# Causal mask of attention scores: added by VectorE in PSUM instead of by an identity matmul

### What is the reference?

```python
def attn(x, W_Q, W_K, W_V, W_O):          # x: layer-normed, [8, 2048, 2048]
    q = einsum('bsd,hed->bhse', x, W_Q)   # 16 heads, 128 each
    k = einsum('bsd,hed->bhse', x, W_K)
    v = einsum('bsd,hed->bhse', x, W_V)
    scores = einsum('bhse,bhme->bhsm', q, k) / sqrt(128)
    causal = triu(ones((2048, 2048), dtype=bool), k=1)
    scores = where(causal, -1e9, scores)
    z = einsum('bhsm,bhme->bhse', softmax(scores), v)
    return einsum('bhse,hde->bsd', z, W_O)
x = x + attn(layernorm(x), ...)
x = x + ffn(layernorm(x), A, B, Wr, br)
```

### Which lines change?

The identity matmul that added the mask to the diagonal block, as a second accumulation in PSUM, is left out. VectorE adds the same mask to the same 128 columns of PSUM in place, in front of the maximum of the chunk that holds the diagonal, and waits for its own addition before that maximum.

```diff
             def scores(seq):
...
                     elif n == 0:
                         pe.wait_ge(xT_ev, NT)
-                        pe.wait_ge(c_mask, 2)
...
                         mm = pe.matmul(sc[n % 3][:, o:o+k1-k0], qT[h % 2][:, tile*128:(tile+1)*128],
-                                       kT[h % 2][:, k0:k1], start=True, stop=(k1 < keys))
-                    if end == keys:
-                        o = keys - 128 - c * 1024
-                        mm = pe.matmul(sc[n % 3][:, o:o+128], idb[:], maskU[:], start=False, stop=True)
+                                       kT[h % 2][:, k0:k1], start=True, stop=True)
                     mm.then_inc(s_mm, 1)
...
+            def mask_diagonal(seq, n, o):
+                if seq == 0:
+                    dve.wait_ge(c_mask, 2)
+                block = sc[n % 3][:, o:o+128]
+                then_own(dve.tensor_tensor(block, block, maskU[:], op=ALU.add))
+
             def row_max(seq):
...
                     dve.wait_ge(s_mm, n + 1)
+                    mask_diagonal(seq, n, keys - 128)
+                    dve.wait_ge(dve_own, own[0])
                     dve.tensor_reduce(nmx[:, r:r+1], sc[n % 3][:, 0:keys], axis=AX.X, op=ALU.max,
                                       negate=True).then_inc(s_max, 1)
                 else:
                     for c in range(2):
                         n = chunk_id(seq, c)
                         dve.wait_ge(s_mm, n + 1)
+                        if c == 1:
+                            mask_diagonal(seq, n, keys - 1152)
+                            dve.wait_ge(dve_own, own[0])
                         then_own(dve.tensor_reduce(negm[:, r, c:c+1], sc[n % 3][:, 0:min(1024, keys - 1024 * c)],
```

### Where does the old version spend its time?

How to read it: one execution, slowest core, us unless ns; L and a number is a source line. 1 busy time by engine, 2 the same in 40 slices (tenths; PEclk the granted TensorE clock), 3 DMA queues, 4 the chain that set the end, 5 groups by cost and what they waited for, 6 DMA issues and landing times.

```text
span 1452.0 us, 25777 instructions; the slowest of 8 cores (1438.8 to 1452.0 us)
## 1 busy us (share of the span) xinstructions
PE 1315.2 (91%) x8256; PEld 764.9 (53%) x8256; DVE 759.8 (52%) x1600; ACT 572.2 (39%) x1217; POOL 265.0 (18%) x539
## 2 busy tenths in 40 slices
PE   3799999999999999999999999965658999999995
PEld 2564665665566566566566546543324444444442
DVE  4755546546555555655654666544533444455453
ACT  2444545545545554554554555543420111011010
POOL 2113111111111111211111111010121122222222
PEclk9999999999999999999999999997869999999998
DMA  8909979989989898897997998487695343443443
GB/s 203 311 24 136 127 101 128 126 106 124 115 104 134 113 121 109 126 122 101 137 118 107 125 131 127 87 153 109 136 173 149 88 119 115 130 144 104 116 117 102
DMA packets 375585, 182.09 MB, mean 125 GB/s; under 512 B 327328, under 2 KB 361632, under 8 KB 373280
## 3 DMA queue, kind: packets, MB, share of 16 engines
q1 hardware_dynamic: 322448, 96.51, 40.7%
q0 software_dynamic: 53008, 83.95, 33.7%
HBM read 121.70 MB, written 29.36 MB: 104 GB/s over the span
## 4 chain that ended last, share of the span: by engine, by line
PE 76%; DMA 10%; DVE 5%; issue 4%; ACT 3%; SPq 1%; POOL 0%; DVEq 0%; ACTq 0%; POOLq 0%
PE acc L352 25%; PE sc L407 15%; PE acc L341 13%; PE acc L389 7%; PE sc L372 7%; DMA pT<-pbig 6%; PE sc L425 4%; DVE negm L534 2%; ACT pbig L687 2%; DMA wvp<-wv 2%; PE acc L445 2%; PE sc L445 2%; DMA xst<-x 2%; DVE bst L510 1%; PE sc L376 1%
## 5 line engine op out<-in xcount | busy, mean ns | idle before, releaser
L352 PE MATMUL acc<-xnT,wqk 128*128 128x512 bf16 x2048 | 463.8, 380 | 2.7 <-ACT zT L675 2.3
L534 DVE TENSOR_REDUCE negm<-sc 128x1 f32<-128x1024 f32 (+7 forms) x256 | 241.7, 985 | 238.1 <-PE sc L372 220.3
L352 PEld LDWEIGHTS acc<-xnT,wqk 128*128 128x128 bf16 x2048 | 196.3, 98 | 222.4 <-issue 6.3
L687 ACT ACTIVATE pbig<-sc,nmx 128x1024 bf16<-128x1024 f32 (+7 forms) x256 | 234.9, 924 | 98.2 <-DVE nmx L537 97.3
L341 PE MATMUL acc<-wvp,xnT 128*128 128x256 bf16 x2048 | 249.1, 276 | 3.3 <-DMA wvp<-wv 3.3
L407 PE MATMUL sc<-woT,zT 128*128 128x512 bf16 x1024 | 228.4, 381 | 0.0
L341 PEld LDWEIGHTS acc<-wvp,xnT 128*128 128x128 bf16 x2048 | 196.7, 99 | 34.8 <-issue 7.8
L389 PE MATMUL acc<-pT,vs 128*128 128x256 bf16 x1024 | 143.3, 287 | 59.4 <-DMA pT<-pbig 50.8
L372 PE MATMUL sc<-kT,qT 128*128 128x512 bf16 (+3 forms) x640 | 165.1, 356 | 21.1 <-ACT pbig L687 17.2
L407 PEld LDWEIGHTS sc<-woT,zT 128*128 128x128 bf16 x1024 | 100.7, 99 | 121.6 <-issue 2.7
L389 PEld LDWEIGHTS acc<-pT,vs 128*128 128x128 bf16 x1024 | 102.5, 102 | 92.1 <-issue 66.4
(11 more groups left out here) (74 smaller groups left out, 1050.0 us busy)
## 6 DMA issues: line engine op xcount, KB each, us to landing
xst<-x SPq DMA_DIRECT2D x16, 1024.0 KB, 14.4
xt<-x POOLq DMA_DIRECT2D x64, 256.0 KB, 3.9
out<-xt POOLq DMA_DIRECT2D x64, 256.0 KB, 3.0
wob<-wo POOLq DMA_DIRECT2D x64, 128.0 KB, 5.9
woT<-wob POOLq DMA_DIRECT2D x16, 512.0 KB, 6.3
wqk<-wq POOLq DMA_DIRECT2D x60, 128.0 KB, 4.7
wvp<-wv POOLq DMA_DIRECT2D x56, 128.0 KB, 5.0
wqk<-wk POOLq DMA_DIRECT2D x56, 128.0 KB, 4.1
```

What stands on the lines that cost most here:

```text
L352: mm = pe.matmul(acc[b][:, 0:512], wqk[:, n % 3, dc, :], xnT[:, j, dc, :], start=(dc == 0), stop=(dc == DC-1))
L534: then_own(dve.tensor_reduce(negm[:, r, c:c+1], sc[n % 3][:, 0:min(1024, keys - 1024 * c)], axis=AX.X, op=ALU.max, negate=True))
L687: act.activation(p_rows(seq)[:, 1024*c:1024*c+w], sc[n % 3][:, 0:w], AF.Exp, bias=nmx[:, seq % 4:seq % 4 + 1], accum_out=sums[:, seq % 4, ...
```

### What were the times without the change?

| | before |
|---|---|
| median of 3 runs | 1461.25 us (1456.07 to 1569.37) |
| profiled execution | 1453.76 us, span of its slowest core 1452.0 us |
| TensorE busy | 1315.2 us, 91% of the span |
| VectorE busy | 759.8 us, 52% |
| ScalarE busy | 572.2 us, 39% |
| GpSimd busy | 265.0 us, 18% |
| chain that ended last | TensorE 76%, DMA 10%, VectorE 5%, issue 4%, ScalarE 3% |

### What was expected?

It took TensorE as the limit in the fourteen main heads, with latency counting in the last stretch of the scores. Sum: 1461 - 13 (matmuls) + 12 (main heads) + 5 (last two heads) = 1465 us, between 1444 and 1492.

### Did it help?

Run time went up by 0.87%.

| | before | after |
|---|---|---|
| median | 1458.71 us (7 runs) | 1468.48 us (7 runs) |
| ratio of times | | 1.0087, 95% interval 1.0051 to 1.0122 |
| profiled execution | | 1468.48 us, span of its slowest core 1465.8 us |

The change made the kernel slower by 0.87%, which is 12.7 us of 1458.7 (7.4 to 17.8 us by the interval). Each median includes one run of over 1560 us (in that of the kernel after, four cores had a granted clock of 0.88 to 0.90); the ratio leaves these two runs out, so it says more than the 9.8 us between the medians. The change is clear of noise and within 2%.

What follows compares the result with a forecast made beforehand.

Steps and rivals of the forecast that it cites:

- the delay's price: Exponentials 0.34 us later, paid where TensorE lacks other work: 12 us in the main heads, 5 us in the last two.
- the 5 us for the last two heads: Last two heads: the 0.34 us delay is paid in half of the 32 steps, making 5 us.
- the value product's wait for the transposed probabilities: Main heads: where the delay is mostly paid, two to three times per head, 14 x 2.5 x 0.34 = 12 us.
- worst case: Delay paid in about half of all steps, 44 us, score buffers free later: about 1500 us; slower by over 2%, 0.20.
- The 50.8 us: Value product's wait for transposed probabilities, given for the whole program, as the main place of payment in the main heads.
- The matmuls' worth: TensorE: 256 identity matmuls go, worth 0.05 us each, about 13 us, nearly all on its path.
- the transposes may swallow a part: The transposes' DMA wait may swallow part of what TensorE gains; no size given.

### Why was the prediction right in its range, and which term was off?

**The main cause.** The kernel became 12.7 us slower because the addition stands between the scores and the maximum: the exponentials, and with them the freed score buffers and the transposes, come about 0.39 us later in each of 256 steps. With the mask left out altogether the kernel took 0.9958 of the time before; with the addition in front of the maximum 1.0087. The difference, 18.8 us, is the price of the delay.

| identity matmul | VectorE's addition | delay of the maximum | ratio to before, slowest core (95%) | mean of the eight cores' spans |
|---|---|---|---|---|
| yes | none (the kernel before) | 0 | 1 | 1446.8 us (± 0.4) |
| no | none (no mask at all) | 0 | 0.9958 (0.9931 to 0.9985) | 1440.8 us (± 0.9) |
| no | behind the maximum | 0 | 0.9965 (0.9934 to 0.9996) | 1440.4 us (± 0.9) |
| no | in front, not waited for | 0.20 us | 1.0015 (0.9988 to 1.0041) | 1449.2 us (± 0.8) |
| no | in front, waited for (the kernel after) | 0.39 us | 1.0087 (1.0051 to 1.0122) | 1457.2 us (± 0.7) |
| yes | in front, waited for | 0.39 us | 1.0073 (1.0044 to 1.0102) | 1460.1 us (± 0.6) |

The last column is worked out from the recorded spans of all cores over the runs behind the ratios, with its standard error. The kernel after ran earlier than the other five, and its ratio is to runs of the kernel before taken beside it.

It is the position that costs, not the work: an addition of the same shape behind the maximum left the time at that of no mask, with VectorE as busy (809 us) as in the kernel whose addition stands in front and isn't waited for. And it is the length of the delay: the first 0.20 us cost 8.4 us of the mean span, the next 0.19 us 8.0 us. Score matmuls and exponentials did not get longer beside the addition (357 and 922 ns, 356 and 924 before), and the granted clock was 1.00 in the middle stretch in both kernels; so nothing in the rows points to contention in PSUM or to the clock.

**The size of the delay's price: right in sum, in part by luck.** The prediction took a delay of 0.34 us, paid in two to three steps of each of the first 14 heads and in half of the last 32 steps, 12 + 5 = 17 us. Measured without the identity matmul were 18.8 us by the slowest core and 16.4 us by the mean of the eight; with the matmul kept, 10.6 and 13.3 us. Shared over all steps 18.8 us are 18.8 / 256 = 0.07 us a step, under a fifth of the delay: most of it is hidden. The number of steps was taken and not read from rows, and the 5 us for the last two heads did not appear. From the first maximum to the last one of head 13, the profiled execution took 814.5 us before and 822.2 after (mean of the eight cores); from there to the last maximum of head 15 140.6 and 139.9 us. Against the three kernels with less delay and no identity matmul the first stretch is 11.5 to 17.2 us longer after the change, the second 1.7 to 4.9 us shorter. These are single executions, and each such difference has a standard error of about 1.6 us.

**Where it is paid: partly right.** The prediction named the value product's wait for the transposed probabilities. In heads 0 to 12, which end at about 880 us, this grew from 10.3 to 19.1 us, on the mean of the eight cores. But the wait of the scores for a free buffer, which the prediction had only in its worst case, doubled as well, from 5.3 to 10.1 us, and the projections' wait behind a late value product from 2.7 to 5.8 us. The 50.8 us that the prediction gave for the wait for transposes in the main heads was misread: on that core 4.1 of them lie in heads 0 to 12 and the rest behind 931 us, in the last two heads. From 880 to 1090 us this wait was 38.0 us before and 34.6 after, on the mean of the eight cores.

**The matmuls' worth: the term that failed.** The prediction counted 256 x 0.05 us = 13 us as nearly all on TensorE's path. The spacing is right, and the work is gone: in the profiled executions of the four kernels without these matmuls TensorE was 10.0 to 13.4 us less busy than before (mean of the eight cores; a few records are missing). But taking them away, and adding nothing, brought 6.1 us (2.2 to 10.1). Beside the addition it brought less: by the slowest core nothing that can be seen (1.0073 with both masks, 1.0087 with the addition alone), by the mean of the eight cores 2.9 us, give or take 2. That the matmuls are worth less beside the delay than without it is likely, but barely clear of noise. TensorE was busy 97% of the middle stretch and still not the only limit: a part of what it saves is spent at its next waits. Without the mask its waits in heads 0 to 12 rose from 23.2 to 30.3 us, 3.0 of these 7 us for the transposed probabilities and the rest spread over the other waits. The prediction said that the transposes may swallow a part, but put no number into the sum. Which wait takes how much stays open: the kernel with the addition behind the maximum took the same time as the one without the mask, and its waits in this stretch were 25.3 us.

**The sum.** It said 4 us slower and called it no change; 12.7 us were measured, 7.4 to 17.8. Of the 9 us between, 7 are the matmuls (13 counted, 6.1 measured) and 2 the delay (17 counted, 18.8 measured). The 18.8 us were themselves worked out from the 12.7 and the 6.1, so that the terms add up is no test of them; the test is the kernel that has the delay and keeps the matmul. The wide range, 1444 to 1492 us, held the 1468.48 us; the strongest case for slower, 1500 us, needed the delay to be paid in half of all steps, and the price came to that of 48 of 256 (18.8 / 0.39).

### What carries over to other kernels?

Moving a small operation from the busiest engine to an idle one is judged by where it lands, not by how much room that engine has: in front of a result that others wait for, the addition here put 0.39 us of latency into each step and cost 18.8 us, behind it nothing that could be measured. The time freed on an engine that is 97% busy is not all gain where the engine soon meets its next wait; to size it, take the operation out altogether and time that. Here both parts had to be measured alone, and together: of the 13 us of matmul time, 6.1 us came back as a shorter kernel without the delay, and about 3 us, by the mean of the eight cores, with it. That mean also showed differences that the slowest core's time left open.

### What did the runs show of the hardware?

The wait of a VectorE instruction for the one just ahead of it is as dear as a small instruction. With the wait the maximum started 0.39 us (median) after the start of the 128 x 128 addition; without it, with the addition writing to SBUF instead of PSUM, 0.20 us. The addition's own row hardly differed, 290 and 282 ns. The kernel before shows the same where both instructions write to SBUF: of two one-element instructions with rows of 0.16 us, the second starts 0.26 us (median) after the first where it waits for it, and 0.11 us where it doesn't, as here at 710 us on core 5.

```profile
709.85 0.16 DVE L537 TENSOR_TENSOR nmx<-negm 128x1 f32<-128x1 f32 x1
709.96 0.16 DVE L550 RECIPROCAL rinv<-sums 128x1 f32<-128x1 f32 x1
```

So an instruction's row ends later than the moment when an independent successor can start, and durations alone don't tell what one costs in a row of others; the distance of the starts does.

The Trainium skill states on the page "Perfetto Trace Analysis", section "Optimizing Scalar/DVE Operations", that of an instruction's fixed overhead the profiled latency is about twice the engine's busy part, since the acknowledgement of the write overlaps with the next instruction. The 0.20 us between the starts beside a row of 0.28 us agree in kind; the factor of two for the overhead alone is shown by no run here. On the page "VectorE: DVE Perf Modes", section "The DRAIN you can't avoid", the Trainium skill says of a chain of copies that a semaphore after each costs nothing extra. These runs don't agree for short instructions: the wait costs 0.19 us behind the addition and 0.16 us between the one-element instructions, and the two kernels that differ in the addition's wait, and in where it writes, took 1.0015 and 1.0087.
